# Sequence stage of an early-fusion block: loop bodies of four periods, the second norm on ScalarE, the score mask in two instructions, ranks and features earlier

## The chip, the cores and the metric

The kernel runs on one core of one Trainium2 chip. A core has TensorE (PE in the rows; its weight loads are PEld), VectorE (DVE), ScalarE (ACT), GpSimd (POOL) and SyncE (SP, which only issues DMAs here). Each engine runs its own list of instructions in order, and the lists meet at semaphores. The metric is the device time of one execution in microseconds. Three runs of the kernel before took 2205.56, 2210.82 and 2210.2 us, median 2210.2.

## The reference, cut to what matters

All arrays are float32. Three parts follow each other: 32 images are cut into patches and projected to 196 tokens of 192 values each, 77 text tokens are appended, so that each of the 32 sequences has L = 273 tokens; a block with linear attention and a gated feed-forward runs on each sequence; and a mixture of 8 experts, two per token, closes. The change touches the second part and the router of the third:

```python
x_norm = rmsnorm(x, ln_w)
latent = silu(x_norm @ w_comp)                      # 192 -> 128
q, k, v = split(latent @ w_qkv)                     # 12 heads of 16
q = rope(rmsnorm(q, qn_w)); k = rope(rmsnorm(k, kn_w))
q_f = elu(q) + 1; k_f = elu(k) + 1                  # "features"
sem_amp, sem_phase, ctx_amp, ctx_phase = sigmoid((latent @ w_reso)[..., 0:4])   # phases times pi
gate = clip(sigmoid(sem_amp*ctx_amp*cos(sem_phase - ctx_phase)*temperature)*1.2 - 0.1, 0.05, 0.95)
kv_input = einsum('blhd,blhe->blhde', k_f, v) * gate * dt
kv_states = cumsum(kv_input / df, axis=1) * df      # decayed running sums over the tokens
out = einsum('blhd,blhde->blhe', q_f, kv_states) / den
x = x + rmsnorm(out, memn_w) @ w_proj * silu(latent @ w_outgate)
xn = rmsnorm(x, ffn_ln_w)                           # "second norm"
x = x + silu(xn @ w1) * (xn @ w2) @ w3
# router of the experts, for each token of the layernormed result
logits = flat @ router_w.T; top_w, top_i = top_k(softmax(logits), 2)
```

## The kernel before, in words

The first stage makes tokens (to about 300 us of the profile), the second, `sequences`, takes the 32 sequences (to about 1525 us), the third runs the experts' tasks (to the end). Only `sequences` changes.

A sequence's 273 tokens lie as NCH = 3 chunks of CH = 91 tokens on the partitions. Four stages of work run in a software pipeline, each on another sequence: Front (layernorm, latent, q, k, v, features, gate), Attention (scores and running sums), Back (projection, second norm, feed-forward) and Tail (router: norm, logits, top two, rank of each token in its expert). One **period** does Front of sequence m, Attention of m-1, Back of m-2 and Tail of m-3. Each engine has one function, `period` (VectorE has two, `period_begin` and `period_end`), that writes its own share of a period in a fixed order by hand; this order alone decides what stands behind what. The helper `periods` writes the first three periods out, then a loop on every engine, then the rest. The loop body before holds two periods, and runs (32 - 4) / 2 = 14 times. On VectorE the body is end, begin, end, begin, so its jump back lies in the middle of a period, between `top` and `sums`; on the other engines it lies between two periods.

The steps that the prediction names, in the order of a period on TensorE:

- `state(0)`, `state(1)` (L1225): running sums of the chunks, which wait for GpSimd's weighted values `v_ext` (L1094). VectorE masks them into `states` (L734).
- `scores(q)` (L1238): 12 small products into four PSUM banks, SC = (0, 1, 4, 5), one per group r of 32 rows. VectorE multiplies each bank with the causal mask (L742, one instruction per bank), which also sets the banks free for the next chunk's products.
- `att_t` (transposes, L1169), `project` (L1175), `values(q)` (L1253, L1256), `flat_t`, `logits` (L1316).
- `norm2_t`: transposes of `xn2`, the second norm's result, which VectorE wrote (L778). ScalarE copies them to `back_t` (L1007).
- `x_t` (L1169 on `x_n`), its copy on ScalarE (L950), `sums_t` (L1263), `latent` (L1190), its SiLU on ScalarE (L954), `ranks` (L1323, L1324), `qk` (L1196), `rest` (L1201).
- `up(0)` to `up(3)` (L1290) and `down(0)` to `down_last` (L1297, L1301): the feed-forward. ScalarE applies SiLU to each quarter (`silu(m)`, L1011), VectorE multiplies (`hidden(m)`, L783).
- `qk_t(q)` (L1211): transposes of the features of chunk q; `qk_t(2)` goes into the same banks as `qk_t(0)` and waits for ScalarE's copy of those (L985).

On VectorE a period goes on with `sums` (L750 to L752), `places` (L841 to L850), `head_norm` (a chain of small steps, L672 on), `gate_argument` (L638 to L650), in whose gaps `features(q)` (L715) and `hidden(m)` stand, `gate`, the statistics of the next sequence (`norm_in`), and `residual` (L789), which waits for the last `down`. ScalarE's features are an Exp (L978) and a ReLU (L979); a load of the activation table stands ahead of the first Exp and ahead of `silu(3)`.

Of the kernel before, what the change touches and what calls it, by code (L numbers as in the profile page):

```python
# [10 lines left out]
CH = 91  # L11
# [360 lines left out]
def sequences(nc, mem, I, out):  # L372
# [7 lines left out]
    FIRST, LOOPS = 3, (B - 4) // 2  # L380
    assert B % 2 == 0 and B >= 6
# [4 lines left out]
    with ExitStack() as ctx:  # L386
# [92 lines left out]
        class Seq:  # L479


            def __init__(self, i, m):
                self.n, self.lane, self.half = i * 2 + m, m % 2, i + m // 2
# [3 lines left out]
        def periods(eng, begin, end):  # L487
# [13 lines left out]
            with eng.Fori(0, LOOPS) as i:  # L501
                for u in range(FIRST, FIRST + 2):
                    end(*stages(i, u))
                    begin(*stages(i, u + 1))
            end(*at_edge(FIRST + 2 * LOOPS))
            for m in range(FIRST + 2 * LOOPS + 1, B + 3):
                begin(*at_edge(m))
                end(*at_edge(m))
# [47 lines left out]
        def _(dve):  # L556
# [63 lines left out]
            class Front:  # L620
# [12 lines left out]
                def gate_argument(self, k):  # L633
                    self.wait(rest_a, NCH - 1, NCH)
                    par = tg[:, :, 0:NPAR].rearrange("p c (h j) -> p c h j", j=4)
# [3 lines left out]
                              V.tensor_scalar(g3(g[3]), par[:, :, :, 2], 1.0, None, ALU.add))  # L639
# [80 lines left out]
            class Attention:  # L720
# [37 lines left out]
            class Back:  # L758
# [33 lines left out]
            class Tail:  # L792
# [44 lines left out]
                def places(self):  # L837
                    self.wait(rk_mm)
                    before = bank[3][0:CH, 0:NCH * E].rearrange("p (c e) -> p c e", c=NCH)
# [829 lines left out]
```

## Time and profile before

| | |
|---|---|
| median of three runs | 2210.2 us |
| the profiled execution, its own time | 2199.16 us |
| its span, first to last instruction | 2197.3 us |
| TensorE busy over the span | 1969.8 us, 90% |
| VectorE | 1360.2 us, 62% |
| ScalarE | 1109.8 us, 51% |
| GpSimd | 760.2 us, 35% |
| mean granted TensorE clock | 0.959 of full speed |
| DMA, mean over the span | 85 GB/s |

The shares are means over three stages with different limits: from 1600 us to the end TensorE is busy for 586.0 of 597.0 us with the experts' products, and nothing of the change is there. A matmul row of float32 counts each product twice, since each is executed as two passes with a weight load each. In a timeline row the first number is the start, the second the time from the start to the end of the merged instructions; the bracket at the end gives the idle time of the engine just before and what ended it. "issue" there means that nothing in the profile ended it.

### The profile page before, as it was taken

The numbers are of one execution on the slowest core, as the hardware profiler recorded it, in microseconds if no ns is written. First come the engines' busy times: TensorE is split into PE (matmuls) and PEld (weight loads), VectorE is DVE, ScalarE is ACT, GpSimd is POOL, SyncE is SP. The second block draws the span as 40 slices with busy tenths as digits, with TensorE's granted clock in tenths as the row PEclk, the third lists the DMA queues.
The fourth block names the chain that finished last, engine by engine and source line by source line (L and its number), as shares of the span: only waits on it lengthen the run. The fifth ranks groups of instructions, "written<-read, shape, count | busy, mean of one in ns | idle before, by whom it ended". The sixth has DMA issues, their size and how long they took to land. (4 is left out here: it accounts for less than half of the span.)

```text
span 2197.3 us, 47088 instructions
## 1 busy us (share of the span) xinstructions
PE 1969.8 (90%) x15392; PEld 1687.5 (77%) x15392; DVE 1360.2 (62%) x4675; ACT 1109.8 (51%) x2542; POOL 760.2 (35%) x702
## 2 busy tenths in 40 slices
PE   3899679999999999999999999994699999999997
PEld 3886457777677777767777776774699999999997
DVE  4221568787888878788887878864244444444442
ACT  2552455554655555565555556541354454455452
POOL 4100113343333334333333433333144444444444
PEclk9999579999999999999999999996799999999999
DMA  9861300100101011010101101011687787787784
GB/s 239 176 138 26 69 12 25 30 28 24 31 23 35 24 29 30 24 31 23 35 24 28 30 24 31 24 32 51 172 188 179 187 189 179 185 191 178 184 191 91
DMA packets 211700, 187.41 MB, mean 85 GB/s; under 512 B 52532, under 2 KB 192792, under 8 KB 211544
## 3 DMA queue, kind: packets, MB, share of 16 engines
q1 hardware_dynamic: 179480, 157.11, 26.9%
q0 software_dynamic: 32112, 29.23, 8.8%
q14 instruction: 84, 0.69, 0.1%
q8 instruction: 24, 0.39, 0.1%
HBM read 140.31 MB, written 48.09 MB: 86 GB/s over the span
## 5 line engine op out<-in xcount | busy, mean ns | idle before, releaser
L1578 POOL DMA_INDIRECT out<-task_out,task_ids x159 | 264.3, 1662 | 393.5 <-DVE task_out L1511 336.8
L1131 POOL DMA_INDIRECT dispatched<-rows,dest x192 | 232.4, 1211 | 322.7 <-DVE rows L850 263.7
L1620 PE MATMUL psum<-task_w,task_hidden 128*128 128x192 f32 x1908 | 318.9, 327 | 0.5 <-DVE task_out L1509 0.5
L1620 PEld LDWEIGHTS psum<-task_w,task_hidden 128*128 128x128 f32 x1908 | 308.9, 190 | 0.8 <-issue 0.8
L1290 PE MATMUL psum<-back_t,w 96*128 96x273 f32 x1024 | 249.4, 396 | 0.0
L1290 PEld LDWEIGHTS psum<-back_t,w 96*128 96x128 f32 x1024 | 195.0, 192 | 49.0 <-issue 11.2
L1547 ACT ACTIVATE task_hidden<-psum,task_b 128x384 f32<-128x384 f32 x318 | 183.0, 580 | 81.1 <-PE psum L1609 79.3
L1537 ACT ACTIVATE task_w_hi<-task_w 128x768 fp32r<-128x768 f32 x106 | 83.8, 837 | 250.2 <-DMA task_b<-expert_b 250.2
L742 DVE TENSOR_TENSOR scores<-psum,cst 91x273 f32<-91x273 f32 x384 | 142.2, 429 | 25.1 <-PE psum L1238 25.0
L1007 ACT ACTIVATE back_t<-psum 96x546 f32<-96x546 f32 x64 | 39.8, 622 | 226.5 <-PE psum L1169 226.5
L352 PE MATMUL psum<-w_class,pixels_t 128*128 128x192 f32 (+1 forms) x840 | 140.2, 333 | 11.9 <-DVE pixels_t L255 11.8
L1509 DVE TENSOR_TENSOR task_out<-psum,task_b 128x192 f32<-128x192 f32 x159 | 56.9, 358 | 147.4 <-PE psum L1620 147.4
L1494 DVE TENSOR_TENSOR task_x_t_lo<-psum,task_x_t_hi 128x384 fp32r<-128x384 f32 x53 | 29.5, 558 | 190.4 <-ACT task_x_t_hi L1542 190.3
L1211 PE MATMUL psum<-cst,qk_feat 91*128 91x91 f32 x576 | 71.4, 266 | 77.0 <-DVE qk_feat L715 58.9
L352 PEld LDWEIGHTS psum<-w_class,pixels_t 128*128 128x128 f32 (+1 forms) x840 | 115.4, 163 | 25.7 <-issue 12.1
L1211 PEld LDWEIGHTS psum<-cst,qk_feat 91*128 91x128 f32 x576 | 54.6, 152 | 100.7 <-DVE qk_feat L715 98.7
L1609 PE MATMUL psum<-task_x_t_hi,task_w_hi 128*128 128x384 f32 x318 | 115.7, 364 | 7.8 <-DVE task_x_t_tail L1497 7.8
L1011 ACT ACTIVATE silu_h<-psum 128x273 f32<-128x273 f32 x128 | 51.0, 398 | 139.5 <-PE psum L1290 139.1
L1094 POOL TENSOR_TENSOR v_ext<-v,gate_tmp 91x576 f32<-91x576 f32 x32 | 37.2, 1164 | 239.2 <-DVE gate_tmp L709 239.2
L1487 DVE TENSOR_TENSOR task_w_lo<-task_w,task_w_hi 128x768 fp32r<-128x768 f32 x106 | 96.9, 955 | 29.7 <-ACT task_w_hi L1537 28.0
L1238 PE MATMUL psum<-qk_feat_t 32*91 32x96 f32 x2304 | 107.1, 262 | 5.5 <-DVE scores L742 5.4
L1609 PE MATMUL psum<-task_x_t_lo,task_w_hi 128*128 128x384 f32 x318 | 107.8, 339 | 0.0
(213 smaller groups left out, 4645.1 us busy)
## 6 DMA issues: line engine op xcount, KB each, us to landing
task_w<-in_ffn_w SPq DMA_DIRECT2D x53, 576.0 KB, 4.2
task_w<-in_ffn_w SPq DMA_DIRECT2D x53, 384.0 KB, 4.3
task_w<-in_ffn_w SPq DMA_DIRECT2D x106, 192.0 KB, 4.5
pixels<-in_x SPq DMA_DIRECT2D x28, 672.0 KB, 11.8
task_rows<-dispatched SPq DMA_DIRECT2D x53, 288.0 KB, 3.3
h<-tokens SPq DMA_DIRECT2D x34, 204.8 KB
h_again<-tokens SPq DMA_DIRECT2D x34, 204.8 KB
out<-h SPq DMA_DIRECT2D x32, 204.8 KB
```

The costliest lines, as they stand in the source:

```text
L352: last = nc.tensor.matmul(bank[r0:r1, 0:D], xt[:, u % 2, hh, c * 128 + r0:c * 128 + r1], wv[:, hh, rowclass[hh], col, c * D:(c + 1) * D], ...
L742: V.tensor_tensor(sm[:, q % 2, r, :].rearrange("p (g t) -> p g t", g=GR), bank[SC[r]][0:CH, 0:GR * CW].rearrange("p (g t) -> p g t", g=GR) ...
L1131: PO.indirect_dma_start(out=mem.xs, out_offset=bass.IndirectOffsetOnAxis(ap=di[:, t.lane, q, j:j + 1], axis=0), in_=row[:, t.lane, j, q, : ...
L1211: last = TR(bank[QT[q] + kk][:, g * CH:(g + 1) * CH], qf[:, h0:h0 + 4, :].rearrange("p h d -> p (h d)"), ident)
L1238: product = MM(bank[SC[r]][0:CH, g * CW:(g + 1) * CW], qt[32 * r:32 * r + 32, 1, g, q * CH:(q + 1) * CH], qt[32 * r:32 * r + 32, 0, g, q * ...
L1290: last = MM(bank[FB[m] + j][:, 0:L], w12[:, kk, j, m * 128:(m + 1) * 128], xb[:, kk, :], start=(kk == 0), stop=(kk == 1))
L1487: V.tensor_tensor(w1s[1][:, p, kk, :], w1[:, p, kk, :], w1s[0][:, p, kk, :].bitcast(f32), ALU.subtract).then_inc(w1_lo, 1)
L1537: nc.scalar.activation(w1s[0][:, p, kk, :], w1[:, p, kk, :], ACT.Copy).then_inc(w1_hi, 1)
L1547: nc.scalar.activation(hid[:, p, m, :], UP[m % 4][:, 0:T], ACT.Gelu, bias=b1[:, p, m:m + 1]).then_inc(gelu, 1)
L1578: nc.gpsimd.indirect_dma_start(out=out, out_offset=bass.IndirectOffsetOnAxis(ap=ids[:, u % 4, q:q + 1], axis=0), in_=ys[:, p, q, :], in_of ...
L1609: last = MM(UP[m % 4][:, 0:T], w1s[w][:, p, kk, m * 128:(m + 1) * 128], xts[x][:, p, :], start=(n == 0), stop=(n == len(parts) - 1))
L1620: last = MM(DOWN[q % 2][:, 0:D], hid[:, p, m, q * 128:(q + 1) * 128], w2[:, p, m, :], start=(m == 0), stop=(m == NM - 1))
```

## The change

Five edits, all in `sequences`:

1. The loop bodies on all engines hold four periods; the loop runs 7 times in place of 14.
2. `norm2` moves from VectorE to ScalarE, as three activations (Copy with a scale per partition). ScalarE's `norm_out(0)`, which writes `x_ln`, moves up from behind `latent` to just ahead of it.
3. The score mask takes two adjacent banks in one instruction. On VectorE `scores(0)` stands ahead of `state`, on TensorE between `state(0)` and `state(1)`.
4. TensorE's `ranks` moves ahead of `sums_t(1)`, into PSUM bank 4, and `latent` ahead of `sums_t(2)`. `qk` writes bank 4 too, so it waits until VectorE has read the ranks (`rk_read`); VectorE does `places` ahead of `sums`.
5. In `gate_argument`, `hidden(2)` and `features(0)` come first. ScalarE copies `qk_t(0)` ahead of `silu(3)`.

```diff
-    FIRST, LOOPS = 3, (B - 4) // 2
+    FIRST, LOOPS = 3, (B - 4) // 4
...
             with eng.Fori(0, LOOPS) as i:
-                for u in range(FIRST, FIRST + 2):
+                for u in range(FIRST, FIRST + 4):
                     end(*stages(i, u))
                     begin(*stages(i, u + 1))
...
   VectorE
                 def gate_argument(self, k):
                     self.wait(rest_a, NCH - 1, NCH)
+                    if k:
+                        k.hidden(2)
+                    features0 = lambda: self.features(0)
...
-                              V.tensor_scalar(g3(g[3]), par[:, :, :, 2], 1.0, None, ALU.add))
+                              V.tensor_scalar(g3(g[3]), par[:, :, :, 2], 1.0, None, ALU.add), meanwhile=features0)
...
-                    self.link(cosine(5), meanwhile=lambda: self.features(0))
-                    self.link(cosine(4), meanwhile=lambda: k and k.hidden(2))
+                    self.link(cosine(5))
+                    self.link(cosine(4), meanwhile=lambda: self.features(1))
                     self.link(cosine(3))
-                    self.link(cosine(2), meanwhile=lambda: self.features(1))
+                    self.link(cosine(2))
...
                 def scores(self, q):
-                    for r in range(4):
-                        self.wait(sc_mm, 4 * q + r, 4 * NCH)
-                        V.tensor_tensor(sm[:, q % 2, r, :].rearrange("p (g t) -> p g t", g=GR),
-                                        bank[SC[r]][0:CH, 0:GR * CW].rearrange("p (g t) -> p g t", g=GR)[:, :, 0:CH],
-                                        c("causal", CH).unsqueeze(1).to_broadcast([CH, GR, CH]), ALU.mult).then_inc(sc_d, 1)
+                    for r in range(0, 4, 2):
+                        self.wait(sc_mm, 4 * q + r + 1, 4 * NCH)
+                        V.tensor_tensor(sm[:, q % 2, r:r + 2, :].rearrange("p r (g t) -> p r g t", g=GR),
+                                        mem.psum[0:CH, SC[r]:SC[r] + 2, 0:GR * CW].rearrange("p r (g t) -> p r g t", g=GR)[:, :, :, 0:CH],
+                                        c("causal", CH).unsqueeze(1).unsqueeze(1).to_broadcast([CH, 2, GR, CH]),
+                                        ALU.mult).then_inc(sc_d, 1)
...
-                def norm2(self):
-                    self.wait(x1_rs)
-                    for q in range(NCH):
-                        last = V.tensor_scalar(xn2[:, q, :], x1[:, q, 0:D], rr[:, 1, q:q + 1], None, ALU.mult)
-                    last.then_inc(xn2_done, 1)
...
   ScalarE
+                def norm2(self):
+                    self.wait(x1_rs)
+                    for q in range(NCH):
+                        last = A(xn2[:, q, :], x1[:, q, 0:D], ACT.Copy, scale=rr[:, 1, q:q + 1])
+                    last.then_inc(xn2_done, 1)
...
                     b.sumsq(1, x1, x1_done, x1_ss)
+                if f:
+                    f.norm_out(0, xln[:, f.lane])
+                if b:
+                    b.norm2()
...
                     f.latent()
-                    if b:
-                        b.wait(x1_done)
-                    f.norm_out(0, xln[:, f.lane])
                     f.qk(0, 1, 2)
...
                     f.features(0, 1, 2)
+                    f.qk_t(0)
                 if b:
                     b.silu(3)
                 if f:
                     f.gate()
-                    f.qk_t()
+                    f.qk_t(1, 2)
...
   TensorE
                     a.state(0)
+                    a.scores(0)
                     a.state(1)
-                    a.scores(0)
...
                     f.x_t()
+                if t:
+                    t.ranks()
                 if a:
                     a.sums_t(1)
+                if f:
+                    f.latent()
+                if a:
                     a.sums_t(2)
                 if f:
-                    f.latent()
-                if t:
-                    if b and not f:
-                        b.wait(x2_a)
-                    t.ranks()
-                if f:
+                    if t:
+                        t.wait(rk_read)
                     f.qk()
...
                         f.wait(qk_sq, 2, NCH)
+                    elif t:
+                        t.wait(rk_read)
                     b.up(0)
...
-                    if t:
-                        t.wait(rk_read)
                     b.down(0)
```

How the instructions stand is shown at three places. First VectorE, from the score masks to the router's top two, before:

```order
L734 TENSOR_TENSOR states<-psum,cst 128x12x17 x2
L742 TENSOR_TENSOR scores<-psum,cst 91x273 x8
L815 TENSOR_SCALAR rows<-h,mean_var,rstd 91x192 x3
L768 SCALAR_TENSOR_TENSOR x<-psum,rstd,out_gate 91x192 x3
L773 TENSOR_TENSOR x<-x,x_ln 91x3x192
L742 TENSOR_TENSOR scores<-psum,cst 91x273 x4
L778 TENSOR_SCALAR x_n<-x,rstd 91x192 x3
L821 COPY logits<-psum 91x24
```

and the same piece after:

```order
L745 TENSOR_TENSOR scores<-psum,cst 91x546 x2
L737 TENSOR_TENSOR states<-psum,cst 128x12x17 x2
L745 TENSOR_TENSOR scores<-psum,cst 91x546 x2
L813 TENSOR_SCALAR rows<-h,mean_var,rstd 91x192 x3
L772 SCALAR_TENSOR_TENSOR x<-psum,rstd,out_gate 91x192 x3
L777 TENSOR_TENSOR x<-x,x_ln 91x3x192
L745 TENSOR_TENSOR scores<-psum,cst 91x546 x2
L819 COPY logits<-psum 91x24
```

The first two masks pass the states, each mask is two instructions of 546 elements, and the three scalings of the second norm are gone. Second ScalarE, at the end of a period (`qk_sq` and `qk` of `qk_rot` are the features, `silu_h` is `silu(3)`, `qk_feat_t` the copies of `qk_t`), before:

```order
L978 ACTIVATE qk_sq<-qk_rot 91x384
L979 ACTIVATE qk<-qk_rot 91x384
L477 REGISTER_ALU
L1011 ACT_TABLE_LOAD
L1011 ACTIVATE silu_h<-psum 128x273
L973 ACTIVATE gate_tmp<-gate_tmp,temperature 91x36
L985 ACTIVATE qk_feat_t<-psum 128x6x91 x3
```

and after:

```order
L974 ACTIVATE qk_sq<-qk_rot 91x384
L975 ACTIVATE qk<-qk_rot 91x384
L981 ACTIVATE qk_feat_t<-psum 128x6x91
L477 REGISTER_ALU
L1013 ACT_TABLE_LOAD
L1013 ACTIVATE silu_h<-psum 128x273
L969 ACTIVATE gate_tmp<-gate_tmp,temperature 91x36
L981 ACTIVATE qk_feat_t<-psum 128x6x91 x2
```

One copy has passed the table load, `silu(3)` and the gate's tanh. Third TensorE around `x_t` (the transposes of `x_n`), before:

```order
L1169 MATMUL psum<-cst,x_n 96x91 x6
L1263 MATMUL psum<-cst,att_sum_t 91x128 x6
L1190 MATMUL psum<-x_t,w_comp 128x273 x2
L1323 MATMUL psum<-picked,cst 91x24
L1324 MATMUL psum<-picked,cst 91x24
L1196 MATMUL psum<-w_latent,latent 91x384 x3
```

and after:

```order
L1173 MATMUL psum<-cst,x_n 96x91 x6
L1327 MATMUL psum<-picked,cst 91x24
L1328 MATMUL psum<-picked,cst 91x24
L1267 MATMUL psum<-cst,att_sum_t 91x128 x3
L1194 MATMUL psum<-x_t,w_comp 128x273 x2
L1267 MATMUL psum<-cst,att_sum_t 91x128 x3
L1200 MATMUL psum<-w_latent,latent 91x384 x3
```

The ranks now stand right behind `x_t`, and half of `sums_t` behind `latent`. In all, TensorE's loop body grows from 419 to 815 instructions of the program, VectorE's from 364 to 657, ScalarE's from 129 to 263.

## Rows read from the trace of the kernel before

**Rows 1.** Stretch: its length, busy PE, PEld, DVE, ACT, POOL; granted clock, DMA share, GB/s.

```profile
700.00:800.00 100.00, 92.01 (x767) 71.57 (x765) 82.94 (x321) 59.35 (x160) 38.18 (x42) 1.00 0.10 28
```

**Rows 2.** Timeline of ScalarE: start, us, instruction. The latent's SiLU in three periods.

```profile
778.36 0.40 ACT L954 ACTIVATE latent<-psum 128x273 f32<-128x273 f32 x1 [1.28 <-PE psum L1190]
...
816.40 0.40 ACT L954 ACTIVATE latent<-psum 128x273 f32<-128x273 f32 x1 [1.28 <-PE psum L1190]
...
854.89 0.40 ACT L954 ACTIVATE latent<-psum 128x273 f32<-128x273 f32 x1 [1.28 <-PE psum L1190]
```

**Rows 3.** Timeline of TensorE over one period and the start of the next.

```profile
775.75 0.67 PE L1169 MATMUL psum<-cst,x_n 91*96 91x91 f32 x6 [0.46 <-ACT back_t L1007]
...
778.81 2.17 PE L1196 MATMUL psum<-w_latent,latent 128*91 128x384 f32 x6 [0.22 <-ACT latent L954]
...
792.97 0.69 PE L1211 MATMUL psum<-cst,qk_feat 91*128 91x91 f32 x6 [1.13 <-DVE qk_feat L715]
...
795.60 0.66 PE L1211 MATMUL psum<-cst,qk_feat 91*128 91x91 f32 x6 [0.68 <-ACT qk_feat_t L985]
796.10 0.82 PE L1297 MATMUL psum<-w,ffn_hidden 128*91 128x192 f32 x4
...
798.05 2.17 PE L1225 MATMUL psum<-v_ext,qk_feat 91*128 91x128 f32 x18
...
801.68 1.77 PE L1238 MATMUL psum<-qk_feat_t 32*91 32x96 f32 x24 [0.17 <-DVE scores L742]
803.38 2.19 PE L1175 MATMUL psum<-w_proj,back_t 96*91 96x192 f32 x12
```

**Rows 4.** Timeline of VectorE over the same stretch and the loop's jump back.

```profile
776.79 0.18 DVE L750 TENSOR_TENSOR den<-psum,den_limit 91x24 f32<-91x24 f32 x1 [0.95 <-PE psum L1263]
...
779.92 0.16 DVE L850 TENSOR_SCALAR rows<-top_w 91x3 f32<-91x3 f32 x1
...
792.37 0.55 DVE L715 SCALAR_TENSOR_TENSOR qk_feat<-qk_sq,qk 91x384 f32<-91x384 f32 x1
...
800.64 0.64 DVE L734 TENSOR_TENSOR states<-psum,cst 128x204 f32<-128x204 f32 x2
...
801.20 1.47 DVE L742 TENSOR_TENSOR scores<-psum,cst 91x273 f32<-91x273 f32 x4
...
806.78 0.76 DVE L773 TENSOR_TENSOR x<-x,x_ln 91x576 f32<-91x576 f32 x1
...
810.17 1.78 DVE L778 TENSOR_SCALAR x_n<-x,rstd 91x192 f32<-91x192 f32 x3 [1.24 <-POOL rstd L1101]
...
816.69 0.18 DVE L750 TENSOR_TENSOR den<-psum,den_limit 91x24 f32<-91x24 f32 x1 [2.82 <-issue]
```

**Rows 5.** Timelines of ScalarE (five rows) and GpSimd (one).

```profile
789.14 1.28 ACT L978 ACT_TABLE_LOAD   x1
...
793.04 1.28 ACT L1011 ACT_TABLE_LOAD   x1
794.34 0.40 ACT L1011 ACTIVATE silu_h<-psum 128x273 f32<-128x273 f32 x1
...
796.30 0.63 ACT L985 ACTIVATE qk_feat_t<-psum 128x546 f32<-128x546 f32 x1 [0.33 <-PE psum L1211]
...
802.07 1.41 ACT L944 ACTIVATE x_n<-h,norm_bias,rstd 91x192 f32<-91x192 f32 x3
...
796.03 1.17 POOL L1094 TENSOR_TENSOR v_ext<-v,gate_tmp 91x576 f32<-91x576 f32 x1 [7.40 <-DVE gate_tmp L709]
```

**Rows 6.** Instruction queues: whole span (one row), 400 to 1410 us, 814 to 815.

```profile
q8 instruction: 24, 0.39, 0.1%
...
q14 instruction: 66, 0.54, 0.2%
...
q14 instruction: 1, 0.01, 2.0%
```

**Rows 7.** A stretch of ten microseconds, columns as in rows 1.

```profile
520.00:530.00 10.00, 8.03 (x39) 6.73 (x39) 6.72 (x31) 6.86 (x17) 5.61 (x6) 0.69 0.07 21
```

More of the change, by code:

```diff
@@ L372, in sequences @@
 def sequences(nc, mem, I, out):
-    FIRST, LOOPS = 3, (B - 4) // 2
-    assert B % 2 == 0 and B >= 6
+    FIRST, LOOPS = 3, (B - 4) // 4
+    assert B % 4 == 0 and B >= 8
     SCALE_MEAN = float(D) ** -0.5
@@ L482, in __init__ @@
             def __init__(self, i, m):
-                self.n, self.lane, self.half = i * 2 + m, m % 2, i + m // 2
+                self.n, self.lane, self.half = i * 4 + m, m % 2, i * 2 + m // 2
         none = lambda *stages: None
@@ L501, in periods @@
             with eng.Fori(0, LOOPS) as i:
-                for u in range(FIRST, FIRST + 2):
+                for u in range(FIRST, FIRST + 4):
                     end(*stages(i, u))
                     begin(*stages(i, u + 1))
-            end(*at_edge(FIRST + 2 * LOOPS))
-            for m in range(FIRST + 2 * LOOPS + 1, B + 3):
+            end(*at_edge(FIRST + 4 * LOOPS))
+            for m in range(FIRST + 4 * LOOPS + 1, B + 3):
                 begin(*at_edge(m))
@@ L838, in places @@
                     self.wait(rk_mm)
-                    before = bank[3][0:CH, 0:NCH * E].rearrange("p (c e) -> p c e", c=NCH)
-                    total = bank[3][0:CH, 32:32 + NCH * E].rearrange("p (c e) -> p c e", c=NCH)
+                    before = bank[4][0:CH, 0:NCH * E].rearrange("p (c e) -> p c e", c=NCH)
+                    total = bank[4][0:CH, 32:32 + NCH * E].rearrange("p (c e) -> p c e", c=NCH)
                     self.link(V.tensor_tensor(base[:, 1, :], base[:, 0, :], total[:, 0, :], ALU.add))
@@ L868, in period_begin @@
                     a.scores(2)
-                if b:
-                    b.norm2()
                 if t:
@@ L876, in period_end @@
                 b, t = b_ and Back(b_), t_ and Tail(t_, Tail.TOP)
+                if t:
+                    t.places()
+                    t.end()
                 if a:
@@ L880, in period_end @@
                     a.end()
-                if t:
-                    t.places()
-                    t.end()
                 if f:
@@ L979, in features, with qk_t @@
                         A(qa[:, q * NQK:(q + 1) * NQK], qc[:, q * NQK:(q + 1) * NQK], ACT.Relu).then_inc(qk_exp, 1)
-                def qk_t(self):
-                    for q in range(NCH):
+                def qk_t(self, *chunks):
+                    for q in chunks:
                         self.wait(tq_mm, q, NCH)
@@ L1054, in period @@
                     f.latent()
-                    if b:
-                        b.wait(x1_done)
-                    f.norm_out(0, xln[:, f.lane])
                     f.qk(0, 1, 2)
@@ L1236, in scores @@
                             if q and g == 0:
-                                self.wait(sc_d, 4 * (q - 1) + r, 4 * NCH)
+                                self.wait(sc_d, 2 * (q - 1) + r // 2, 2 * NCH)
                             product = MM(bank[SC[r]][0:CH, g * CW:(g + 1) * CW], qt[32 * r:32 * r + 32, 1, g, q * CH:(q + 1) * CH],
@@ L1243, in values @@
                 def values(self, q):
-                    self.wait(sc_d, 4 * q + 3, 4 * NCH)
+                    self.wait(sc_d, 2 * q + 1, 2 * NCH)
                     if q < 2:
@@ L1322, in ranks @@
                     src = ohs[:, :, :].rearrange("p c e -> p (c e)")
-                    MM(bank[3][0:CH, 0:NCH * E], c("before", CH), src, start=True, stop=True)
-                    MM(bank[3][0:CH, 32:32 + NCH * E], c("ones", CH), src, start=True, stop=True).then_inc(rk_mm, 1)
+                    MM(bank[4][0:CH, 0:NCH * E], c("before", CH), src, start=True, stop=True)
+                    MM(bank[4][0:CH, 32:32 + NCH * E], c("ones", CH), src, start=True, stop=True).then_inc(rk_mm, 1)
             def period(f_, a_, b_, t_, after):
@@ L1330, in period @@
                     a.state(0)
+                    a.scores(0)
                     a.state(1)
-                    a.scores(0)
                 if b:
@@ L1363, in period @@
                     f.x_t()
+                if t:
+                    t.ranks()
                 if a:
                     a.sums_t(1)
+                if f:
+                    f.latent()
+                if a:
                     a.sums_t(2)
                 if f:
-                    f.latent()
-                if t:
-                    if b and not f:
-                        b.wait(x2_a)
-                    t.ranks()
-                if f:
+                    if t:
+                        t.wait(rk_read)
                     f.qk()
@@ L1389, in period @@
                     b.up(2)
-                    if t:
-                        t.wait(rk_read)
                     b.down(0)
```

## The prediction

> **What bounds the kernel now.** I read first how busy each engine is in the sequence stage. In a stretch of 100 us TensorE is busy for 92.0 us, VectorE for 82.9 and ScalarE for 59.4, at a full granted clock [rows 1]. So TensorE's own list is nearly the bound, and what is to be had is its gaps and the places where it is held to another engine's pace. Second I read the length of a period from ScalarE's SiLU of the latent, one per period: 778.36 to 816.40 is 38.04 us, 816.40 to 854.89 is 38.49 us [rows 2]. The two alternate over the stage: one of the two periods of a loop body is 0.45 us longer. Third I read TensorE's timeline of one period for its idle brackets [rows 3]: 0.46 us ahead of `x_t`, 0.22 ahead of `qk`, 1.13 ahead of `qk_t(0)` (for VectorE's features), 0.68 ahead of `qk_t(2)` (for ScalarE's copy), 0.17 ahead of `scores(1)`. That is 2.66 us. `scores(1)` then takes 1.70 us to the start of `project` (801.68 to 803.38), while the first mask's bank-by-bank pace holds it: the masks run 801.20 to 802.67 and `project` starts 0.71 us after the last [rows 3, 4].
>
> **The masks and their place.** Before, VectorE starts the state masks at 800.64 and the score masks at 801.20 [rows 4], after its norm of the tail. With the order turned the score masks start at 800.64, if `scores(0)` is done by then on TensorE: `state(0)` is 6 of the 18 products of a 2.11 us group that starts at 798.05, so it and `scores(0)` (some 0.7 us) end near 799.5. It is. What is the price of a mask over two banks? One bank costs 0.43 us, and four start 0.35 apart (1.47 for four); an elementwise of 576 elements takes 0.76 against 0.43 for 273, so 1.09 ns an element [rows 4]. A pair is then 0.73 us long and the next can start 0.65 later. Bounds: the 0.43 of one bank if the second were free, and 0.86 of two. The second pair ends at 800.64 + 0.65 + 0.73 = 802.02, and `project` can start 0.71 later, at 802.73 in place of 803.38. `state(1)` and `att_t` fill TensorE until about 801.5, so they do not forbid it. Gain 0.65 us a period. The state masks are needed only by `values(0)`, two microseconds later.
>
> **The second norm on ScalarE.** VectorE's x ends at 807.54; its norm starts 2.63 us later, behind the sum of squares and GpSimd's root, and ends at 811.95 [rows 4]. On ScalarE the norm comes behind `norm_out(0)`. That one takes 1.41 us for three activations of 192 elements, and I price the norm the same [rows 5]; the upper bound is the 1.78 us it took on VectorE, which would be 0.4 us late. ScalarE ends the squares near 809.2, so `norm_out(0)` ends at 810.6 and the norm at 812.0, where VectorE's ended at 811.95. So `norm2_t` is neither earlier nor later against x, and the whole 1.78 us that VectorE loses fall into its own idle time ahead of `sums`: gain nothing, loss nothing. `sums(1)` of ScalarE slips behind it by some 3 us, and its reader `sums_t(1)` stands far behind. If this cover were gone, `x_t` would slip by what the norm is late.
>
> **Ranks, latent, places.** From the start of `x_t` to that of `qk` there are 3.06 us (775.75 to 778.81), and they are a chain: transposes, ScalarE's copy, `latent`, ScalarE's SiLU [rows 3]. Ranks and `sums_t` stand in its gaps before and after; I book 0. The new wait of `qk` for `rk_read` has behind it all the rest of TensorE's list. `sums` and `places` together take VectorE from 776.79 to 780.08 [rows 4], `places` some half of that, and the read is its fourth step of nine: about 0.8 us. The ranks now stand 2.5 us ahead of `qk`, so the wait is hidden, by 1.7 us. `norm_out(0)` no longer stands ahead of ScalarE's copies of `qk`: they started after 778.36 + 0.40 + 1.41, near 780.1, and the first third of `qk` is there at 779.5 [rows 2, 3, 5]. That brings VectorE's head norm forward by about 0.5 us, and the features with it; what that is worth is decided in the next part. In the two last periods, without a Front, `up(0)` now waits for `rk_read`: 2 times 0.5 = +1 us.
>
> **The end of a period.** `features(0)` starts at 792.37 before [rows 4]; with 0.5 from the head norm and some more from standing ahead of most of the gate's steps it would start near 791.4. The 1.13 us nearly vanish, and so do the 0.68, since the copy of `qk_t(0)` no longer waits for the gate. But another chain ends last. After `silu(2)` ScalarE loads a table at 789.14 (1.28 us), does six feature activations, loads again at 793.04, and does `silu(3)` at 794.34; `down(3)` starts at 796.10 [rows 3, 5]. The change puts a copy of 0.63 us ahead of the second load. So `silu(3)` ends at 794.34 + 0.63 + 0.40 = 795.37, VectorE's product of 0.43 at 795.85, and `down(3)` starts at 795.9 in place of 796.1. Of the 1.81 us of idle that the edit removes, 0.2 are gained: the rest comes back as waits for the features of chunks 1 and 2 and for `hidden(3)`. The gate's tanh slips with `silu(3)`. GpSimd's weighting starts 0.6 us later than 796.03, and ends near 797.8, when `state(0)` is due at 797.85 [rows 5]: what is late next, by nothing yet.
>
> So a period loses 0.65 + 0.2 = 0.85 us. It is 28 periods of the loop and one behind it: 29 x 0.85 = **-24.7 us**.
>
> **Loops of four.** At its jump back VectorE is idle for 2.82 us with nothing to release it, from 813.87 to 816.69; in the other period it is 0.95 us, for TensorE [rows 4]. That makes the long period long: 14 x 0.45 = 6.3 us. After the change there are 7 such jumps, and VectorE reaches them 1.78 us earlier against `sums`, without the norm. I book all 6.3 as gone: **-6.3 us**; the lower bound is half of it.
>
> TensorE's own jump is another matter. Queue q8 brings instructions in packets of 16 KB (24 make 0.39 MB); it moved none from 400 to 1410 us, while q14 moved 66, five for each turn of the loop, one of them at VectorE's pause [rows 6]. So one engine's body was kept and another's fetched anew each turn, and I read q14 as VectorE's and q8 as TensorE's. Its program has 1904 instructions for 24 packets, 79 each; the body of 419 is 5.3 packets, the new one of 815 is 10.3. That 5.3 are kept is shown, that 10.3 are isn't. If they aren't, TensorE runs its body from fresh packets, which I price at nothing while the fetch goes on in order, but at each jump back it may pause. Bounds for a pause: 0, and VectorE's 2.82 us. TensorE's pause would lie ahead of `state(0)`, where 0.65 us are absorbed, since the masks wait for VectorE anyway, and its queued products of `down` go on meanwhile. I take 1.3 us for each of 7 turns, half-way since no row is nearer: **+9 us**.
>
> The Trainium skill (Runtime: NRT & Kernel Launch, Instruction fetch mechanics) states 128 KiB of instruction memory for the PE and 32 KiB for the others, and that a taken branch to a target outside the window forces a fetch. By it the new body of some 165 KB (an estimate from the packets) isn't kept. The trace agrees for the old one, 85 KB and no q8 packet, and disagrees for VectorE, whose 364 instructions would fit by the page and are fetched anew.
>
> **Sum.** -24.7 - 6.3 + 9 + 1 = -21 us. Against the profiled execution's own 2199.2 us that is 2178. The median of the runs shown is 2210.2, 11 us above it, so the forecast is 2210.2 - 21 = **2189 us**.
>
> **Rivals.**
> - *The body is kept, or the fetch is hidden.* Then +9 falls away. Besides, the granted clock falls to its lower level, 1.2 GHz, after TensorE's idle stretch ahead of `qk_t(0)` in four of the periods: one ten-microsecond stretch has 0.69 [rows 7], up to 3.1 us lost. With shorter idle the falls (9 us in all) may go too. -31 - 9 = -40: 2170 us. For it: TensorE has products queued over the jump, which VectorE had not. Against: idle of 1.6 us a period remains there, in pieces.
> - *TensorE's jump costs more than all gains* (the slower side). It pauses for 2.82 us or more, 2.2 of it on the path, and after that idle the clock falls each time, for up to 3.1 more: 7 x 5.3 = 37 against gains of 30. That is 2217 us; it decides from 4.3 us a turn on, and at 6 us a turn it is 2222. For it: VectorE's bracket, and that every fall seen follows an idle stretch. By the rule of the Trainium skill (Runtime: NRT & Kernel Launch, Instruction fetch mechanics) this is the case to fear. Against: TensorE's queue holds work over the jump, and the clock held through idle of 1.1 us in most periods.
> - *The waits only move.* If `project` is held by ScalarE's `back_t` or the head of the period by GpSimd's values, the 0.85 us go to 0.1: -3 - 6 + 10 = +1: 2211 us. This is "the change doesn't do what it says"; for it, the margin of 0.05 us ahead of `state(0)`.
>
> **How the numbers follow.** Forecast case (2178 to 2198) 0.46, body kept or falls gone (2160 to 2178) 0.22, waits only move 0.14, the jump 0.18. The range that leaves out 2 in 10 is 2164 to 2214. This kernel's measurement can tell 0.3%, 6.6 us, from no change. Faster by more: 0.46 + 0.22 = 0.68. Within it: 0.14. Slower: 0.18.
>
> **What the profile after would show.** Ordinary periods of 37.2 us; a period in four that is longer, where TensorE is idle ahead of `state(0)` for 1 to 3 us with "issue"; q8 packets through the whole stage, about ten per turn. `project` 0.65 us earlier after `state(0)`. No 1.1 us ahead of `qk_t(0)` but a wait of 0.4 us for `hidden(3)` ahead of `down(3)`, and `silu(3)` later by 0.6 against `silu(2)`. Wrong I would be if q8 stays silent in the loop, if a period is under 36.8 (then ScalarE's chain didn't hold it) or over 37.8, or if the clock falls at every turn.

## The result, and the profile after

The kernel after took 2222.2 us in the median of 20 runs (2203.4 to 2235.5), the kernel before, run beside it, 2206.1 us. The ratio is 1.0062, 95% interval 1.0041 to 1.0084 (1.0062 is the quotient of the means; that of the medians is 1.0073). So it is 0.6% slower, where 1% faster (2189 us) was forecast. The profiled execution has a span of 2215.7 us against 2197.3.

First the length of a period, from VectorE's last step of the gate, which runs once in each. The first two rows are its first and its last time in the trace of the kernel before that these spans use:

```profile
333.82 0.19 DVE L709 TENSOR_TENSOR gate_tmp<-gate_tmp,decay_from 91x36 f32<-91x36 f32 x1
...
1452.42 0.19 DVE L709 TENSOR_TENSOR gate_tmp<-gate_tmp,decay_from 91x36 f32<-91x36 f32 x1
```

and the same two in the timeline of the kernel after:

```profile
336.87 0.19 DVE L712 TENSOR_TENSOR gate_tmp<-gate_tmp,decay_from 91x36 f32<-91x36 f32 x1
...
1474.47 0.19 DVE L712 TENSOR_TENSOR gate_tmp<-gate_tmp,decay_from 91x36 f32<-91x36 f32 x1
```

The same 29 periods take 1118.6 us before and 1137.6 after, 19 us more. The increase is not spread over them. Of the 29, 23 are 37.21 us long (37.14 to 37.22), 0.83 less than the ordinary 38.04 of [rows 2]. The other six hold a jump back of TensorE's loop (seven turns, so six jumps; the prediction counted seven). They are 44.6, 51.8, 39.4, 51.7, 42.7 and 51.6: together 58.6 us more than 37.21.

The latent's SiLU of the kernel after shows one of each, an ordinary 37.21 us (750.39 to 787.60) and one of 50.33 us (624.17 to 674.50); they answer to [rows 2]:

```profile
624.17 0.40 ACT L950 ACTIVATE latent<-psum 128x273 f32<-128x273 f32 x1 [1.28 <-PE psum L1194]
...
674.50 0.40 ACT L950 ACTIVATE latent<-psum 128x273 f32<-128x273 f32 x1 [2.45 <-PE psum L1194]
...
750.39 0.40 ACT L950 ACTIVATE latent<-psum 128x273 f32<-128x273 f32 x1 [1.28 <-PE psum L1194]
...
787.60 0.40 ACT L950 ACTIVATE latent<-psum 128x273 f32<-128x273 f32 x1 [1.28 <-PE psum L1194]
```

TensorE's timeline of the kernel after, around the jump within the long one:

```profile
642.37 1.46 PE L1305 MATMUL psum<-w,ffn_hidden 128*91 128x192 f32 x8
645.87 0.93 PE L1229 MATMUL psum<-v_ext,qk_feat 91*128 91x128 f32 x6 [2.03 <-issue]
646.73 0.81 PE L1242 MATMUL psum<-qk_feat_t 32*91 32x96 f32 x24
647.46 2.93 PE L1229 MATMUL psum<-v_ext,qk_feat 91*128 91x128 f32 x12
```

TensorE is idle for 2.03 us ahead of `state(0)`, released by nothing ("issue"), and then `state(1)`, 1.60 us in an ordinary period (771.33), takes 2.93. The stretches behind it (columns as in [rows 1]) say why:

```profile
640.00:650.00 10.00, 7.22 (x63) 6.24 (x62) 6.79 (x28) 3.38 (x11) 4.62 (x6) 0.86 0.09 24
650.00:660.00 10.00, 10.00 (x100) 8.21 (x99) 5.49 (x12) 2.92 (x7) 0.32 (x2) 0.50 0.01 2
660.00:670.00 10.00, 10.00 (x81) 7.22 (x80) 1.89 (x15) 4.78 (x15) 2.13 (x2) 0.50 0.15 43
670.00:680.00 10.00, 9.85 (x32) 6.31 (x32) 4.47 (x18) 4.47 (x14) 4.43 (x5) 0.60 0.10 29
```

The granted clock is at its lower level, 1.2 GHz, for some 31 us, from about 647.3 to 678. TensorE shows busy for nearly all of it: only the clock column tells that it works at half speed. This does not follow every jump: of the six, three have a fall of some 31 us, one of 10, one of 7, and the third jump (a pause of 1.59 us, period 39.4) has none. The instruction queues, over 400 to 1400 us (two rows) and in the one microsecond from 642 (one row), answer to [rows 6]:

```profile
q8 instruction: 75, 1.23, 0.5%
q14 instruction: 51, 0.42, 0.1%
...
q8 instruction: 1, 0.02, 8.5%
```

q8, silent in this stage before, brings 75 packets. The one shown moves in the last microsecond in which TensorE still works on `down`, some 1 us ahead of the pause (643.83 to 645.87), and no other moves until 647. At all six jumps a q8 packet moves 0.5 to 1.5 us ahead of the pause's start. Rows of an ordinary period of TensorE answer to [rows 3]:

```profile
764.14 0.69 PE L1215 MATMUL psum<-cst,qk_feat 91*128 91x91 f32 x6 [0.21 <-DVE qk_feat L718]
...
766.99 0.69 PE L1215 MATMUL psum<-cst,qk_feat 91*128 91x91 f32 x6 [0.56 <-DVE qk_feat L718]
767.87 0.89 PE L1301 MATMUL psum<-w,ffn_hidden 128*91 128x192 f32 x4 [0.18 <-DVE ffn_hidden L781]
...
769.89 0.83 PE L1229 MATMUL psum<-v_ext,qk_feat 91*128 91x128 f32 x6
...
771.33 1.60 PE L1229 MATMUL psum<-v_ext,qk_feat 91*128 91x128 f32 x12
...
774.58 2.19 PE L1179 MATMUL psum<-w_proj,back_t 96*91 96x192 f32 x12
```

From `state(0)` to `project` it takes 4.69 us, where it was 5.33. Ahead of the three `qk_t` the idle is 0.21, 0.25 and 0.56, ahead of `down(3)` 0.18. ScalarE shows the chain of which the prediction spoke:

```profile
686.81 1.28 ACT L974 ACT_TABLE_LOAD   x1
...
690.60 0.61 ACT L981 ACTIVATE qk_feat_t<-psum 128x546 f32<-128x546 f32 x1
691.23 1.28 ACT L1013 ACT_TABLE_LOAD   x1
692.52 0.40 ACT L1013 ACTIVATE silu_h<-psum 128x273 f32<-128x273 f32 x1
```

`silu(3)` starts 5.71 us after the first table load, 5.20 before (789.14 to 794.34, [rows 5]): the copy stands in between and costs 0.51, where 0.6 was expected.

### The profile page after: what moved, and what is told of

The parts are those of the page before. It is cut to its first block and busy times, and to the rows that moved or that the text cites. A ratio compares the mean times of both kernels' runs of the same rounds, so it can differ in the third digit from the quotient of the medians.

```text
span 2215.7 us, 46383 instructions
## 1 busy us (share of the span) xinstructions
PE 2002.3 (90%) x15392; PEld 1702.0 (77%) x15392; DVE 1304.2 (59%) x4387; ACT 1144.7 (52%) x2638; POOL 763.9 (34%) x702
## 5 line engine op out<-in xcount | busy, mean ns | idle before, releaser
L745 DVE TENSOR_TENSOR scores<-psum,cst 91x546 f32<-91x546 f32 x192 | 129.9, 716 | 31.6 <-PE psum L1242 31.6
L1301 PE MATMUL psum<-w,ffn_hidden 128*91 128x192 f32 x512 | 105.8, 330 | 5.8 <-DVE ffn_hidden L781 5.8
L1215 PEld LDWEIGHTS psum<-cst,qk_feat 91*128 91x128 f32 x576 | 51.7, 146 | 74.1 <-DVE qk_feat L718 74.1
```

Source lines behind the costliest of these rows:

```text
L745: V.tensor_tensor(sm[:, q % 2, r:r + 2, :].rearrange("p r (g t) -> p r g t", g=GR), mem.psum[0:CH, SC[r]:SC[r] + 2, 0:GR * CW].rearrange(" ...
L1215: last = TR(bank[QT[q] + kk][:, g * CH:(g + 1) * CH], qf[:, h0:h0 + 4, :].rearrange("p h d -> p (h d)"), ident)
L1301: MM(bank[2 + q][0:CH, 0:D], hid[:, m, q * CH:(q + 1) * CH], w3[:, m, :], start=(m == 0), stop=(m == 3))
```

## The experiments

Each is the kernel after with the edit shown. The three "undone" kernels and `pe_flat` stand on `loops2`, which has bodies of two periods; `both_jumps` stands on `jump_moved`, `idle_only` on `both_jumps`, and `before_pe4` on the kernel before. In all but `four_oldstart` the helper `periods` takes the length of the body, so that each engine can have its own. The ratio is to runs of the kernel before made beside each kernel, whose medians were 2204.5, 2205.8 and 2201.4 us in the three sets; it can differ by 0.1% from the quotient of the medians (`idle_only` by more, see there). "Ordinary period" and "periods with a jump" are read from one profiled execution each.

| kernel | median, us | ratio to before (95%) | ordinary period | periods with a jump |
|---|---|---|---|---|
| loops2 | 2173.2 | 0.9849 (0.9822, 0.9877) | 37.21 | 37.9 to 38.3 |
| pe2_rest4 | 2167.3 | 0.9828 (0.9793, 0.9864) | 37.21 | 37.9 to 38.4 |
| before_pe4 | 2225.0 | 1.0097 (1.0059, 1.0136) | 38.0 | 40.0 to 40.5, once 51.5 |
| jump_moved | 2167.0 | 0.9827 (0.9791, 0.9862) | 37.21 | 38.0 to 38.3 |
| both_jumps | 2161.9 | 0.9795 (0.9766, 0.9824) | 37.21 | 37.21 |
| pe_flat | 2173.4 | 0.9863 (0.9838, 0.9888) | 37.13 | 37.9 to 38.4 |
| idle_only | 2198.5 (six of ten runs) | 1.0040 (1.0004, 1.0076) | 37.21 | 38.7 to 38.9, later 42.0 |
| four_oldstart | 2207.5 | 1.0021 (1.0003, 1.0039) | 37.73 | 40.2 to 40.7 |
| masks_undone | 2199.9 | 0.9971 (0.9949, 0.9993) | 37.88 | 38.4 to 39.0 |
| norm2_undone | 2181.3 | 0.9885 (0.9850, 0.9920) | 37.32 | 38.2 to 38.4 |
| features_undone | 2179.2 | 0.9872 (0.9837, 0.9906) | 37.46 | 38.2 to 38.6 |

**Bodies of two again.**

```diff
-        def periods(eng, begin, end):
+        def periods(eng, begin, end, body=2):      # the default, on all engines
```

> The kernel after, with loop bodies of two periods on all engines as before; all other edits kept. Theory J (the loss is TensorE's jump back: the body of four periods is not kept, TensorE pauses about 2 us for its instructions, and the granted clock then falls for 10 to 30 us): no q8 packets in the loop, periods of 37.2 us with at most 0.45 us more at VectorE's jump, clock falls as rare as in the kernel before; 29 x 0.83 = 24 us less than the kernel before, 2175 to 2185. Rival R (the clock falls come from the new order of the products at the start of a period, not from the jump): falls of 10 us and more remain, 2200 or above.

Theory J holds: 2173.2 us, no fall of the clock between 330 and 1470 us of its profiled execution, one q8 packet in 400 to 1400 us. Two things were off: the time lies 2 us below the range, and VectorE's jump costs 1.0 us each time, not 0.45.

**Two on TensorE alone.**

```diff
-        def periods(eng, begin, end):
+        def periods(eng, begin, end, body=4):
...
-            periods(pe, none, period)
+            periods(pe, none, period, 2)
```

> The kernel after, with loop bodies of two periods on TensorE alone and of four on the other engines. Theory J: as with two periods everywhere, 2172 to 2185, at most 3 us below it for the 7 jumps of VectorE that go. Rival R2 (the loss needs the long bodies of the other engines, ScalarE's or VectorE's fetches): 2210 to 2225, as the kernel after.

2167.3: TensorE's body alone decides. It lies 5 us below the forecast's low end. VectorE jumps 6 times in place of 13, and the seven jumps that go are worth 7 x 0.9 = 6.3 us, which is the distance to loops2.

**Four on TensorE alone, in the kernel before.**

```diff
-            periods(pe, none, period)
+            periods(pe, none, period, 4)
```

> The kernel before with one edit: TensorE's loop body holds four periods. Theory J: q8 packets throughout the stage, a pause of 1.6 to 2 us at each of 7 jumps and clock falls behind most of them; slower than the kernel before by 25 to 60 us, 2230 to 2265. Rival R (the new order of the products causes the falls): pauses alone, 7 x 1.2 = 8 us, 2214.

The direction is J's, and the size falls short of its range: 1.0097, some 20 us. The pauses are 1.26 to 1.74 us. J also had falls behind most of the jumps, and that failed: five of the six are followed by none, and one by a fall of some 31 us. The short falls of this trace follow idle ahead of `qk_t`, as in the kernel before. The one long fall, in TensorE's timeline and the clock of the stretch behind:

```profile
1120.01 2.39 PE L1231 MATMUL psum<-v_ext,qk_feat 91*128 91x128 f32 x18 [1.43 <-issue]
```

```profile
1130.00:1140.00 10.00, 10.00 (x109) 7.45 (x107) 5.59 (x16) 3.03 (x10) 2.13 (x2) 0.50 0.07 20
```

So a long fall is not bound to come with the jump, and it does not need the new order of the products either: `state(1)` stands ahead of `scores(0)` here.

**TensorE's jump at another place.** The period is split in two functions, so that the jump stands between them, as VectorE's does:

```diff
                     b.up(2)
+
+            def period_end(f_, a_, b_, t_, after):
...
                     b.down(0)
...
-            periods(pe, none, period)
+            periods(pe, period_begin, period_end)
```

> The kernel after with bodies of four, but TensorE's jump back stands between up(2) and down(0), behind 24 products of the feed-forward (5.5 us), instead of ahead of state(0). If TensorE's queue holds enough work over the fetch (theory J1), the pause is hidden: no idle with issue, no long clock falls, 2168 to 2180. If the pause is as long wherever it stands (rival J2), it shows ahead of down(0), about 2 us; then dense work follows and the clock recovers soon or doesn't fall: 2185 to 2200. If the fetch has nothing to do with it (rival), 2215 to 2225 as the kernel after.

J1 holds: 2167.0 us with bodies of four, 1 us below its range, and no idle with "issue" is left on TensorE in the stage. That the 24 products of `up` stand in the queue while the instructions come is the reading that fits; the trace does not show the queue itself.

**Both jumps moved.** The edit is shown against `jump_moved`.

```diff
                 if a:
                     a.scores(2)
-                if t:
-                    t.top()
 
             def period_end(f_, a_, b_, t_, after):
...
                 if t:
+                    t.top()
                     t.places()
```

> Bodies of four on all engines, TensorE's jump back between up(2) and down(0) as in jump_moved, and VectorE's jump back moved from behind top to ahead of it, where VectorE is idle about 1.8 us for the logits anyway. In loops2 each of VectorE's jumps makes a period 1.0 us longer, since qk waits for places behind it. If the idle at the jump is a fetch that can hide in waits on both sides, all periods are 37.2 to 37.4 us and 6 us go against jump_moved (2167): 2158 to 2164. Rival: the pause of about 4 us comes on top of the wait for the logits and delays ranks and places as much: 2165 to 2170.

The first theory holds, and this version beats both kernels: 2161.9 us, 0.9795 of the time before. All 29 periods are 37.10 to 37.22 us. Its instructions still come anew in every turn, as the queues show for 400 to 1400 us:

```profile
q8 instruction: 80, 1.31, 0.6%
q14 instruction: 53, 0.43, 0.2%
```

and TensorE's waits there (us in total, times, longest) name no jump any more:

```profile
PE psum L1220 <- DVE qk_feat L724: 28.1, 81, 0.6
PE psum L1178 <- ACT back_t L1014: 12.4, 27, 0.5
PE psum L1205 <- ACT latent L955: 6.8, 27, 0.3
PE psum L1247 <- DVE scores L751: 4.7, 27, 0.2
PE psum L1306 <- DVE ffn_hidden L787: 3.7, 21, 0.2
```

**TensorE written out.**

```diff
-            periods(pe, none, period)
+            periods(pe, none, period, 0)      # 28 periods, no loop
```

> Kernel loops2 with TensorE's 28 periods written out, without a loop on that engine. It fetches every instruction anew, but never jumps back. If the jump alone costs (theory J), no idle with issue on TensorE, q8 packets throughout, the same periods as loops2 (37.2 and 38.2), 2170 to 2177. If the fetching itself slows TensorE (rival), ordinary periods over 37.4 and 2180 or more.

69 q8 packets in 400 to 1400 us, no pause, and ordinary periods of 37.13 us, 0.08 shorter than with the loop. The time, 2173.4 us, is that of loops2. So fetching in order costs nothing that these runs can tell; the jump does.

**The same idle without a fetch.** GpSimd's weighting of the values comes 2.25 us later in every fourth period:

```diff
-            def values(n):
+            def values(n, late=False):
...
+                if late:
+                    for k in range(2):
+                        PO.tensor_tensor(idle[:, k], v[:, :, :], v[:, :, :], ALU.mult)
                 PO.tensor_tensor(ve[:, :, :, 0:DH], v[:, :, :].rearrange("p c (h d) -> p c h d", d=DH),
```

> Kernel both_jumps (2162 us, no pause at a jump, no clock fall) with two extra products on GpSimd (2.3 us, into an unused tile) ahead of its weighting of the values, in every fourth period: state(0) then waits about 2 us there, as at the jump of the kernel after, but without any fetch. If the length of TensorE's idle at this place makes the clock fall (theory C), falls of 3 to 30 us follow most of the 7 pauses: 2162 + 8 + 7 x 4 to 7 x 8, 2190 to 2225. If the fall needs the fetch (rival), 7 pauses of 1.2 to 1.9 us alone: 2170 to 2176.

Here `late` is set in every fourth period. TensorE's timeline shows the fourth of the eight pauses, with GpSimd as releaser, and the stretch of ten microseconds around it the clock:

```profile
791.87 0.94 PE L1239 MATMUL psum<-v_ext,qk_feat 91*128 91x128 f32 x6 [1.88 <-POOL v_ext L1108]
```

```profile
790.00:800.00 10.00, 8.13 (x78) 7.28 (x79) 7.70 (x20) 1.93 (x4) 5.26 (x7) 0.69 0.08 23
```

All eight pauses are 1.8 to 1.9 us. The first three are followed by no fall, and their periods are 1.5 to 1.7 us longer; the five others are each followed by a fall of some 7 us, and their periods are 4.8 us longer. Together that is 28.9 us, the distance of the two profiled executions in these 29 periods (1107.9 against 1079.0). Theory C holds as far as it says that no fetch is needed for a fall. That idle alone brings a fall of 31 us isn't shown: the profiled execution, 2188.3 us, has only short ones.

It is also the fastest of ten. The runs spread more than those of any other kernel here: six from 2188.3 to 2213.8 us (median 2198.5), three from 2222.7 to 2224.9, and one of 2875.4 us at a mean granted clock of 0.645; the median of all ten is 2213.6. The ratio on record lies between the quotients of the two medians, 0.9987 and 1.0055. Apart from the run of 2875 us the others' mean granted clock was 0.936 to 0.952, against 0.957 in the profiled one, so the clock fell more in them; no trace shows where, and none shows what happened in the run of 2875 us.

**The order behind the pause.**

```diff
                     a.state(0)
-                    a.scores(0)
                     a.state(1)
+                    a.scores(0)
```

> The kernel after with one order undone: state(1) and the state masks ahead of scores(0) again, as before; masks over two banks stay. The falls behind the jump last 10 to 30 us in the kernel after and mostly under 10 in before_pe4. If the order of the first products sets how long a fall lasts (theory O), falls are short here: 2219 + 29 x 0.5 - 30 = 2200 to 2210. If the order doesn't matter (rival: the tighter idle pieces ahead of the jump, or chance, set it), long falls stay: 2225 to 2240.

TensorE's pauses are the same, and the clock stays at 2.4 GHz:

```profile
651.07 2.16 PE L1229 MATMUL psum<-v_ext,qk_feat 91*128 91x128 f32 x17 [2.01 <-issue]
```

```profile
650.00:660.00 10.00, 8.47 (x137) 7.27 (x138) 7.19 (x21) 2.90 (x6) 2.77 (x7) 1.00 0.09 25
660.00:670.00 10.00, 8.98 (x106) 6.77 (x103) 3.90 (x22) 6.31 (x19) 2.13 (x2) 1.00 0.16 44
```

All six pauses (1.55 to 2.01 us) are followed by no fall. The periods with the jump are 2.5 to 3.0 us longer than 37.73: this is a jump without a fall. The median is 2207.5 us, within theory O's range, though the ordinary period is 0.52 us longer. But the profiled execution, 2196.9 us, is nearly the fastest of ten; seven of the others took 2206.8 to 2211.7 at a mean granted clock of 0.952 to 0.955 against 0.960, so the clock fell more in them, where no trace shows. Theory O's number was met with its help.

Taken together the traces say more than this one. With `state(1)` ahead of `scores(0)` one of 12 jumps (here and in `before_pe4`) was followed by a fall; with `scores(0)` ahead of `state(1)` ten of 12 were (the kernel after and its second look, below), and five of the eight pauses of `idle_only`. The pauses of `before_pe4` are shorter, 1.26 to 1.74 us, but those of this kernel are as long as those of the kernel after. So the order bears on whether a fall comes. The fall of some 31 us in `before_pe4` shows that it does not decide it alone.

**A second look at the kernel after.** No edit.

> The kernel after once more, for a second look at its falls. If each jump's pause is about 2 us and the falls behind it differ by chance, the pauses repeat within 0.3 us (1.6 to 2.0) and the periods with the jump do not: other lengths at the same jumps, between 38.4 and 52 us. If the falls are set by the program, the same jumps show the same lengths (44.6, 51.8, 39.4, 51.7, 42.7, 51.6).

The jump periods are 51.7, 51.4, 39.6, 51.3, 42.8 and 51.4 us, against 44.6, 51.8, 39.4, 51.7, 42.7 and 51.6. Five of six repeat and the first doesn't: in these two executions mostly the program sets them, not wholly. The third jump is again without a fall. The pauses are 1.51 to 2.05 us and do not repeat jump for jump.

**Single edits undone, in loops2.** The mask edit, with both orders:

```diff
-                    for r in range(0, 4, 2):
-                        self.wait(sc_mm, 4 * q + r + 1, 4 * NCH)
+                    for r in range(4):
+                        self.wait(sc_mm, 4 * q + r, 4 * NCH)
```

> Kernel loops2 (the kernel after with bodies of two, 2173 us, ordinary period 37.21) with the mask edit undone: four instructions of one bank, and states ahead of scores(0) on VectorE and TensorE. My step priced the edit at 0.65 us a period by VectorE's pace: ordinary period 37.85, 29 x 0.65 = 19 us more, 2192. Rival: the gain came from elsewhere (head of the period, second norm), period 37.2 to 37.4, 2173 to 2178.

The period is 37.88, so the edit is worth 0.67 us, the priced 0.65. The order alone is 0.52 of it, as four_oldstart shows (37.73). The time, 2199.9 us, rose by 27 us and not by 19. In the profiled executions the 29 periods are 17.8 us longer than in loops2, as forecast; the other 7 us lie ahead of them and behind, and were not looked into.

The second norm:

```diff
                 if a:
                     a.scores(2)
+                if b:
+                    b.norm2()
```

> Kernel loops2 with the second norm back on VectorE ahead of top (norm_out(0) of ScalarE stays early). My step priced the move at nothing: ordinary period 37.2 to 37.3, 2171 to 2176. At VectorE's jump the norm stands ahead again, so the jump comes up to 1.8 us later against qk: those periods longer by up to 1 us, 14 x 1 = 14 us, if TensorE waits there for rk_read: 2185. Rival (the move is itself a gain, since VectorE's norm takes 1.78 us beside GpSimd): period 37.6 or more, 2185 to 2195.

37.32, so 0.11 us a period where nothing was booked. The time, 2181.3 us, lies between the two that were expected. A jump of VectorE costs 0.9 us, about what it does in loops2, though its pause is only 2.8 to 3.0 us here, against 3.7 to 4.2 there: with the norm's three instructions ahead of `top` again, VectorE has work for longer while the fetch goes on. This last is a reading.

Edit 5; only ScalarE's half is shown, VectorE's features and `hidden(2)` go back as well:

```diff
                     f.features(0, 1, 2)
-                    f.qk_t(0)
...
                     f.gate()
-                    f.qk_t(1, 2)
+                    f.qk_t(0, 1, 2)
```

> Kernel loops2 with edit 5 undone: features and hidden(2) at their places in the cosine chain, qk_t(0)'s copy behind the gate. My step says ScalarE's chain to silu(3) holds the end of the period, so the edit is worth 0.2 us a period: 37.4, 2173 + 6 = 2179. Rival: the idle times of 1.13 and 0.68 us ahead of qk_t(0) and qk_t(2) come back in full while the new ones go, period 37.9 to 38.0, 2193 or more.

37.46, so 0.25 us for the booked 0.2; the rival's 37.9 or more did not come. That fits a chain of ScalarE to `silu(3)` that holds the end of a period.

## Why the prediction was wrong, by its own steps

| term | predicted, us | measured, us |
|---|---|---|
| ordinary period | -0.85 each, -24.7 | -0.83 each, -24.1 |
| VectorE's jumps | -6.3 | about -0.9 |
| TensorE's jump | +9 | +11 for the pauses, about +42 for the clock |
| falls of the clock in the kernel before | none booked | -9 |
| the two last periods | +1 | not measured by itself |
| sum over the 29 periods | | +19 |

- **The failing step is "I take 1.3 us for each of 7 turns", with its "+9 us".** It priced a jump of TensorE by its idle time alone and put the clock behind it at nothing. The idle itself was sized well enough: jumps without a fall (four_oldstart) make six periods 16.4 us longer; VectorE's share is 6 x 0.9 = 5.4, so TensorE's pauses cost 11, 1.8 each. The other 58.6 - 16.4 = 42 us of the kernel after are the clock. This split is a difference of two kernels. In the turns with a long fall VectorE's own pause does not show ("issue" stands in three of six turns), so the clock's true share is rather more and VectorE's less.
- **The clock's price was seen in a rival and capped too low.** "TensorE's jump costs more than all gains" had one short fall of up to 3.1 us a turn, by [rows 7], and a chance of 0.18. The fall of [rows 7] runs on into the next stretch (0.96 in 530 to 540): it lasts some 7 us and costs some 3.5, and none in the loop of the kernel before is longer. I took their length for a constant. Behind the jump falls last up to 31 us, and a period with one is 51 to 52 us long. The rival's mechanism is what came. That its 2217 to 2222 us matches the measured 2222 is in part luck: it has 37 to 42 us for seven jumps, while six cost about 53, of which the vanished falls of the kernel before give back 9.
- **The steps on the ordinary period held**, two of three in size: masks 0.67 for 0.65, the end of the period 0.25 for 0.2, but the second norm 0.11 for 0. That the sum fits to 0.02 us is in part luck, since they add up to more than the period gained. From the rows, `state(0)` to `project` is 0.64 us shorter. The undone edits add up to 1.03 against the 0.83 gained. One part of the difference is visible: `x_t` to `qk` is 3.16 us (784.99 to 788.15) for 3.06, so edit 4 costs 0.1. It was not undone by itself, and the rest stays open.
- **"I book all 6.3 as gone" failed too.** A jump of VectorE costs 0.9 to 1.0 us now (pe2_rest4, loops2) and cost 0.45. VectorE's timeline of the kernel after:

```profile
507.58 0.18 DVE L833 TENSOR_TENSOR picked<-one_hot 91x24 f32<-91x24 f32 x1
511.75 0.16 DVE L839 TENSOR_TENSOR expert_fill<-expert_fill,psum 91x8 f32<-91x8 f32 x1 [3.99 <-issue]
...
585.32 0.16 DVE L839 TENSOR_TENSOR expert_fill<-expert_fill,psum 91x8 f32<-91x8 f32 x1 [2.20 <-PE psum L1328]
```

  The pause grew from 2.82 to 3.99 us: it isn't of one length. With the norm back ahead of `top` it is 2.8 to 3.0 (norm2_undone), so the 1.78 us earlier made it longer. And `places`, for which `qk` now waits, stands right behind it. TensorE's `qk` shows 0.67 us of idle for `rk_read` there (512.56). "The wait is hidden, by 1.7 us" is right in ordinary periods alone. I had priced the jump by its old successor, `sums`.
- **The reading of q8 held.** The body of 10.3 packets isn't kept; pe2_rest4 and pe_flat show that only the jump costs. The Trainium skill (Runtime: NRT & Kernel Launch, Instruction fetch mechanics) states 128 KiB of instruction memory for the PE, that instructions are fetched in order mostly hidden, and that a taken branch out of the window stalls the engine for a fetch. The traces agree: some 85 KB show no q8 packets, some 165 KB 75 of them, and the fetch stalls at the jump alone. It also says that kernels prefer full unrolling where possible; here `pe_flat`, written out, takes 2173.4 us, no better than the loop that is kept, 2173.2.
- **The reading of q14 is open in one point.** The prediction says that VectorE's 364 instructions would fit the 32 KiB of the Trainium skill (same section) and are fetched anew all the same. But five q14 packets of 8 KB a turn are 40 KB, if they are all VectorE's. So the case does not show a disagreement; no run tells q14's engines apart.
- "The waits only move" is refuted by the ordinary period of 37.21 us.

## What to carry to other kernels

A jump back to instructions that must be fetched anew cost a pause of 1.3 to 4.3 us here. Look for the engine's instruction queue in the trace, and put the jump where the engine has long work queued or waits anyway. Here that turned 2222 us into 2162 with the same work. Price a new idle stretch on TensorE with the clock that may fall behind it, and not by the length of falls that an idle stretch at another place causes.

## What the runs showed of the hardware that was not expected

- Behind a pause of TensorE of 1.4 to 2.05 us its granted clock fell to 1.2 GHz for some 7, 10 or 31 us, or not at all, with TensorE busy throughout. In the kernel after the fall began 0.7 to 1.9 us after TensorE had resumed, and the clock rose again within `qk` (the long falls) or `project` (the short ones). What sets the length stays open. The order of the products behind the pause bears on whether a fall comes (one of 12 jumps with `state(1)` ahead of `scores(0)`, ten of 12 the other way), and a pause without any fetch is followed by falls too (five of eight, some 7 us each).
- A jump back to instructions not kept stopped VectorE for 2.8 to 4.3 us and TensorE's array for 1.26 to 2.05 us. With 5.5 us of products ahead of the jump no pause of TensorE was left, and with VectorE's waits on both sides of its new place no period was longer.
